# Different starts modulo 256 bytes for the operands of four groups of matmuls

## What was changed

All operands keep their shape, their content and their order of use; only addresses change. With all distances taken modulo 256 bytes (start of the stationary operand's tile less that of the moving one, worked out from the shapes and paddings; the tile slices add multiples of 256):

| matmul | line | before | after |
|---|---|---|---|
| scores: qs, ks | L734 | 0 | 64 |
| expert gate and up: w, xt | L822 | 0 | 64, 128, 192 (three buffers of w) |
| expert down: slot_hs, w | L809 | 0 | 192, 128, 64 |
| output projection: out_t, wo | L764 | 64 | 160, 192, 224, 32 (four tiles) |
| k, q, gate, up from the first batch buffer: weights, xnt0 | L696, L780 | 192 | 192 |
| the same from the second: weights, xnt1 | L696, L780 | 192 | 160 |
| v: xnt0 / xnt1, wv | L709 | 64 / 64 | 64 / 96 |
| weigh: v, probs_t | L748 | 0 | 0 |

The rows for xnt0 take it that its start is already at 192 modulo 256, so that its skip is empty.

```diff
@@ -51,7 +51,8 @@
 DMA = 16
 GROUP = 2
 ZERO_COLS = 512
-FLEX_AT = 229344 - 32 * 1024
+LINE = 256
+FLEX_AT = 229344 - 32 * 1024 - 192
 FIRST_SCATTER = 15
 
 
@@ -65,6 +66,13 @@
 
 
 DOWN_COLS = slice(2 * WPART, 3 * WPART)
+
+
+def skip_to(nc, stack, name, phase):
+
+    past = (phase - (nc.sbuf_base + 31) // 32 * 32) % LINE
+    if past:
+        stack.enter_context(nc.sbuf_tensor("skip_" + name, [P, past // 4], F32))
 
 
 def stage_a(nc, ins, dram, keep):
@@ -349,12 +357,18 @@
 
         xnt = keep["xnt"]
         ks = [[sb(f"ks{r}{hl}", [P, T], F32R) for hl in range(HALVES)] for r in range(2)]
+        skip_to(nc, ctx, "qs", 32)
         qs = [[sb(f"qs{r}{hl}", [P, T], F32R) for hl in range(HALVES)] for r in range(2)]
         v = [sb(f"v{r}", [P, QT, 2 * P]) for r in range(2)]
         probs, probs_at = keep["probs"], keep["probs_at"]
         moved = nc.alloc_sbuf_tensor_at("d_probs_moved", [P, QT, 2, T], F32R, offset=probs_at)
         probs_t = {3: sb("probs_t3", [P, 2, 4, P]), 1: sb("probs_t1", [P, 2, 2, P]), 20: sb("probs_t20", [P, 2, 4, P])}
-        out_t = [[sb(f"out_t{r}{hl}", [P, GROUP, T], F32R) for hl in range(HALVES)] for r in range(2)]
+        out_t = []
+        for r in range(2):
+            out_t.append([])
+            for hl in range(HALVES):
+                skip_to(nc, ctx, f"out_t{r}{hl}", (32, 64, 96, 160)[2 * r + hl])
+                out_t[r].append(sb(f"out_t{r}{hl}", [P, GROUP, T], F32R))
         bias = sb("bias", [P, QT, 2])
         total = {31: sb("total31", [P, 4]), 20: sb("total20", [P, 4])}
         inverse = {31: sb("inverse31", [P, 4]), 20: sb("inverse20", [P, 4])}
@@ -365,7 +379,8 @@
         hs = sb("hs", [P, HALVES, T], F32R)
         def flex(name, shape, dt, at):
 
-            return nc.alloc_sbuf_tensor_at("d_" + name, shape, dt, offset=FLEX_AT + at * 256)
+            shift = 0 if at < 32 else 64 if at < 56 else 128 if at < 80 else 192
+            return nc.alloc_sbuf_tensor_at("d_" + name, shape, dt, offset=FLEX_AT + at * 256 + shift)
 
         rows = [flex(f"rows{r}", [P, QT, D], F32, 16 * r) for r in range(2)]
         xt = flex("xt", [P, HALVES, KD, SLOT_TILE], F32R, 0)
@@ -395,7 +410,7 @@
         tile_start = flex("tile_start", [P, SLOT_TILES], F32, 121)
         expert = flex("expert", [P, SLOT_TILES], F32, 123)
         small = {name: nc.alloc_sbuf_tensor_at("d_" + name, [P, E], I32 if name.endswith("_i") else F32,
-                                               offset=FLEX_AT + 125 * 256 + 64 * n)
+                                               offset=FLEX_AT + 125 * 256 + 192 + 64 * n)
                  for n, name in enumerate(("rank_i", "rank_of_e", "padded_i", "padded", "ends", "offset", "row_i", "row"))}
         assert nc.sbuf_base <= FLEX_AT, nc.sbuf_base
         ring = [ctx.enter_context(nc.psum_tensor(f"d_bank{n}", [P, T], F32)) for n in range(8)]
@@ -1422,7 +1437,10 @@
             "slot": [sb(f"slot{n}", [P, TT], I32) for n in range(2)],
             "weight_row": sb("weight_row", [P, SLOT_TILES], I32),
         }
-        keep["xnt"] = [sb(f"d_xnt{r}", [P, HALVES, KD, T], F32R) for r in range(2)]
+        keep["xnt"] = []
+        for r in range(2):
+            skip_to(nc, ctx, f"xnt{r}", 192 + 32 * r)
+            keep["xnt"].append(sb(f"d_xnt{r}", [P, HALVES, KD, T], F32R))
         keep["probs_at"] = nc.sbuf_base
         keep["probs"] = sb("d_probs", [P, QT, 2, T])
         keep["wo_in"] = nc.alloc_sbuf_tensor_at("wo_in", [P, PAIRS, D], F32, offset=keep["probs_at"])
```

## What the kernel has to compute

```python
x = L0_attn_x                       # [16, 512, 256], float32
xn = layernorm(x)
# attention, 16 heads of 64, causal
q, k, v = (einsum('btd,hdk->bhtk', xn, W) for W in (Wq, Wk, Wv))
wei = softmax(causal(einsum('bhqk,bhsk->bhqs', q, k) * 64 ** -0.5))
attn = (wei @ v).reshape(16, 512, 1024) @ Wo + bo
# mixture of experts: 16 experts, hidden width 128, the best 2 per token, and a shared one
r = sigmoid(xn @ gate_w + gate_b)
val, idx = top_k(r, 2);  val = val / val.sum(-1)
mlp = lambda x, wg, wu, wd: (silu(x @ wg) * (x @ wu)) @ wd
out = x + attn + xn + mlp(xn, shared) + sum_j val[j] * mlp(xn, expert[idx[j]])
```

## The kernel as it stood

| | |
|---|---|
| time, median of 3 runs | 1892.07 us |
| span of the profiled execution | 1890.5 us |
| TensorE matmul, busy | 1844.1 us (98%), 20422 matmuls |
| TensorE weight load, busy | 1675.4 us (89%) |
| VectorE / ScalarE / GpSimd, busy | 74% / 65% / 53% |
| 60 to 500 us: TensorE busy of 440 us | 433.6 us, granted clock 1.00 |
| 900 to 1300 us: TensorE busy of 400 us | 398.6 us, granted clock 1.00 |

### Its profile

How to read it: one execution, slowest core, us unless ns; L and a number is a source line. 1 busy time by engine, 2 the same in 40 slices (tenths; PEclk the granted TensorE clock), 3 DMA queues, 4 the chain that set the end, 5 groups by cost and what they waited for, 6 DMA issues and landing times.

```text
span 1890.5 us, 53361 instructions
## 1 busy us (share of the span) xinstructions
PE 1844.1 (98%) x20422; PEld 1675.4 (89%) x20422; DVE 1399.4 (74%) x4092; ACT 1228.5 (65%) x3354; POOL 1003.3 (53%) x1506
## 2 busy tenths in 40 slices
PE   5899999999999999999999999999999999999998
PEld 2489899999999998999999999999999999998987
DVE  7688887777777776666766776676676788788886
ACT  4566666666676666666666666666666666666664
POOL 0144437786767763343343333433442767776774
PEclk9999999999999999999999999999999999999999
DMA  9645302434343422445455445446443132323222
GB/s 262 217 169 187 133 23 69 148 101 149 116 143 111 148 72 96 140 158 184 146 163 177 153 153 195 147 147 194 155 145 105 57 114 87 107 89 102 88 75 65
DMA packets 158603, 249.91 MB, mean 132 GB/s; under 512 B 27280, under 2 KB 112528, under 8 KB 158352
## 3 DMA queue, kind: packets, MB, share of 16 engines
q1 hardware_dynamic: 134688, 150.79, 24.2%
q0 software_dynamic: 23664, 95.70, 15.8%
HBM read 151.54 MB, written 94.90 MB: 130 GB/s over the span
## 4 chain that ended last, share of the span: by engine, by line
PE 93%; DMA 1%; DVE 0%; ACT 0%; POOL 0%; issue 0%; SPq 0%; POOLq 0%; DVEq 0%
PE d_bank L696 19%; PE d_bank L748 15%; PE d_bank L734 13%; PE d_bank L723 12%; PE d_bank L709 9%; PE d_bank L764 9%; PE d_bank L822 6%; PE d_bank L809 3%; PE d_bank L780 2%; PE d_bank L832 2%; DMA d_x<-queued_rows 1%; PE d_bank L769 1%; PE d_bank L791 1%; POOL d_probs L1351 0%; ACT d_probs L893 0%
## 5 line engine op out<-in xcount | busy, mean ns | idle before, releaser
L1351 POOL TENSOR_SCALAR d_probs<-d_probs,d_inverse 128x512 f32<-128x512 f32 (+3 forms) x1024 | 551.2, 553 | 689.6 <-DVE d_inverse L1028 689.3
L893 ACT ACTIVATE d_probs<-d_probs,d_bias 128x512 f32<-128x512 f32 (+3 forms) x1024 | 562.7, 552 | 154.2 <-DVE d_bias L1022 154.2
L1022 DVE CUSTOM_DVE_ANT_0 d_probs<-d_bank,mask 128x512 f32<-128x512 f32 (+3 forms) x1024 | 430.0, 485 | 1.5 <-PE d_bank L734 1.4
L696 PE MATMUL d_bank<-d_xnt,wqk_all 128*128 128x512 f32 x1536 | 404.4, 399 | 0.6 <-PEq L146 0.6
L696 PEld LDWEIGHTS d_bank<-d_xnt,wqk_all 128*128 128x128 f32 x1536 | 271.1, 188 | 51.2 <-issue 0.7
L748 PE MATMUL d_bank<-d_probs_t,d_v 128*64 128x128 f32 x5120 | 307.8, 275 | 0.1
L748 PEld LDWEIGHTS d_bank<-d_probs_t,d_v 128*64 128x64 f32 x5120 | 276.9, 137 | 16.8 <-issue 5.0
L734 PE MATMUL d_bank<-d_ks,d_qs 64*128 64x512 f32 (+3 forms) x3072 | 273.3, 323 | 4.7 <-issue 3.0
L734 PEld LDWEIGHTS d_bank<-d_ks,d_qs 64*128 64x128 f32 x3072 | 241.0, 186 | 21.0 <-issue 4.5
L723 PEld LDWEIGHTS d_bank<-ident_r,d_probs_moved 64*128 64x128 f32 x5120 | 221.0, 135 | 26.0 <-issue 26.0
L723 PE MATMUL d_bank<-ident_r,d_probs_moved 64*128 64x64 f32 x5120 | 235.4, 245 | 3.6 <-POOL d_probs L1351 3.5
(11 more groups left out here) (126 smaller groups left out, 2162.9 us busy)
## 6 DMA issues: line engine op xcount, KB each, us to landing
queued_rows<-d_zeros SPq DMA_DIRECT2D x79, 256.0 KB, 2.4
d_x<-queued_rows SPq DMA_DIRECT2D x79, 256.0 KB, 3.9
routed_rows<-d_y SPq DMA_DIRECT2D x79, 256.0 KB, 2.8
expert_rows<-d_w SPq DMA_DIRECT2D x32, 384.0 KB, 3.1
a_x_in<-in_L_attn_x SPq DMA_DIRECT2D x16, 512.0 KB, 8.3
xn_rows<-a_xn SPq DMA_DIRECT2D x16, 512.0 KB, 4.9
d_normal<-xn_rows SPq DMA_DIRECT2D x32, 256.0 KB, 3.3
d_base<-in_L_attn_x SPq DMA_DIRECT2D x32, 256.0 KB
```

Of the source, the lines that this page charges most:

```text
L696: last = pe.matmul(to[:, :], wqk[:, n % PAIRS, "qk".index(kind), wa, k, :], xnt[n // PAIRS % 2][:, xb, k, :], start=first, stop=(k == KD - ...
L893: act.activation(part, part, ACT.Exp, bias=bias[:, i, h:h + 1], scale=-1.0, accum_out=total[which][:, at % 4:at % 4 + 1]).then_inc(exp_don ...
L1022: dve.tensor_tensor_reduce(out=probs[:, i, h, 0:cols], in0=bank(f"s{fill}", u, h)[:, at * P:at * P + cols], in1=mask[:, T - cols:T], scale ...
L1351: pool.tensor_scalar(part, part, inverse[which][:, at % 4:at % 4 + 1], 1.0, ALU.mult, ALU.mult).then_inc(norm_done, 1)
```

## A guess before measuring

TensorE was taken as the bound. Experts (4.7 us and 5.2 us) plus scores (nothing to 15 us) gave 10 to 25 us; 14 us was taken, the scores being uncertain, so 1878 us, range 1859 to 1894 us.

## Measured

Run time stayed within half a per cent, up by 0.25%.

The changed kernel takes 1897.59 us (median of nine runs) against 1893.07 us for the kernel before in the same comparison: a ratio of 1.0025, with a 95% interval of 1.0016 to 1.0035. By the ratio that is 4.7 us slower, where 14 us less had been forecast. (A ratio is estimated from all runs of a comparison and is close to, but not exactly, the quotient of the two medians.)

A forecast was written before the change was run, and what follows sets the result against it.

The forecast's parts named there:

- The step that failed: Output projection and second batch buffer: never at distance 0, so nothing was expected from moving them.
- the products that were to stay: Output projection and products reading the second batch buffer: never at distance 0, so no change was expected.
- those that were to gain: Expert matmuls (4.7 us at L822, 5.2 us at L809) and scores (15 us, or nothing if the halves hide it).
- The prediction's own case for a slower kernel: Second-buffer projections, output projection: starts 32 bytes off cost 13 us, scores give nothing; 1895 us; slower had chance 0.14.
- The experts: Expert matmuls L822 and L809: falling to v's level saves 948 x 5 ns = 4.7 us and 474 x 11 ns = 5.2 us.
- The 11 ns by which down's mean stood above v's: Expert down, L809: difference of means to v taken as the cost of distance 0; 474 x 11 ns = 5.2 us.
- The scores: Score matmuls at distance 0: 5 ns for each of 3072 would give 15 us, nothing if the halves hide it.
- TensorE bounds the kernel: Whole kernel: TensorE holds 93% of the chain that ended last, so every nanosecond between two matmul starts counts.

## Looking back

### Why the prediction was wrong

- **The main cause.** The kernel became 4.7 us slower because the change moved two groups of operands that had lain well, at a distance of 64 bytes modulo 256 from their weights (start of the stationary tile less that of the moving one): the second batch buffer, which holds the normalised rows of the odd batches (to 96 for v, and from 192 to 160 for q and k, where the weights are the stationary operand), and the four tiles of attention output that the output projection reads (to 160, 192, 224 and 32). Moved alone in the kernel before, the second buffer made it 0.31% slower (interval 0.22 to 0.40%), with v, the projection that has the buffer as its stationary operand, at 115.3 ns from one matmul's start to the next in the even batches and 119.0 ns in the odd ones. With that buffer put back, the changed kernel was at 1.0013 of the time before, and with the output tiles put back too at 0.9982. The two moves together turn a gain of 0.18% into a loss of 0.25%. That the place of these tiles is the cause is shown; for v, 64 is the best of the three distances tried; which distance is good for the output tiles the runs do not settle.
- **The step that failed** was this: "the output projection and the second batch buffer were never at distance 0, so I expect nothing there". It took 0 to be the one bad distance and all others to be alike. The traces show otherwise: from start to start, v takes 115.3 ns at 64, 118.2 ns at 96 and 119.8 ns at 128. The expert gate and up takes 120.0 ns at 0, and 116.2, 119.1 and 117.8 ns at 64, 128 and 192. By the changes of these gaps, times the counts, the products that were to stay lost 8.7 us, and those that were to gain gained 3.7 us.
- **The prediction's own case for a slower kernel** named the right place, the second buffer and the output tiles, but the wrong mechanism: it blamed starts that are 32 bytes off a multiple of 64. That its 1895 us came near the 1897.6 us measured is luck. With every tile ahead of the expert part started 32 bytes later, at unchanged distances, the time stayed within -0.07 and +0.13% and v at 278 ns a matmul; with the second buffer on a multiple of 64, at a distance of 128, the loss stayed (1.0029). Starts alone do not make this loss.
- **The experts were mis-sized.** The forecast was 9.9 us, of which 4.7 us for gate and up and 5.2 us for down. Measured were 2.2 and 0.6 us. Gate and up fell by 2.3 ns instead of 5: by 3.8 ns with the weight buffer at 64, but by 0.9 and 2.2 ns with the two that came to lie at 128 and 192. The 11 ns by which down's mean stood above v's were not the distance: the first gap of its six took 159 ns before and 160 ns after, and only the others moved, by 1 to 2 ns on the mean.
- **The scores were mis-sized most.** They were to give up to 15 us if each of 3072 matmuls gained 5 ns. A unit's 24 matmuls took 2057 ns before and 2049 ns after: 8 ns times 128 units is 1 us. Going from a distance of 0 to one of 64 between qs and ks gave no more than that; other distances were not tried. The prediction had also read 1.97 us as the time of 24 matmuls, 82 ns each: the row is of 23, and a matmul takes 86 ns. That reading is not a term of its sum.
- **What held:** TensorE bounds the kernel, so gaps between matmul starts turn into time. The changes of the gaps add to 5.0 us where the ratio gives 4.7 us, and in all seven kernels, each profiled once, such sums agree with the measured differences within their intervals. The tiles at distance 0 did cost something, and moving them away paid.

### What to carry to other kernels

Where TensorE streams without waits, as here, the SBUF addresses of its operands can be worth some tenths of a per cent, and a product that already lies well can lose as much as one that lies badly can gain. So move only the tiles whose gaps are above those of a like product, and pad behind them so that every later tile keeps its start; a skip in the middle of an allocation moves everything after it. To judge such a move, compare start-to-start gaps of two buffers within one execution (an even and an odd batch): differences of 3 ns a matmul are plain there, while the total needs many runs.

### What the runs showed of the hardware that was not expected

- The cost of a matmul of 128x128 against 256 columns depends on where its operands lie relative to each other: 113.4 ns at the best positions of v, and up to 125.7 ns at single positions with the buffer at a distance of 128. Shifting all operands of v together by 32 bytes changed nothing (198.1 and 198.0 us busy).
- The partner seems to be also the next matmul's stationary operand. The changed kernel with the second batch buffer alone put back, and the one with the output tiles put back too, differ, modulo 256, only in the output tiles. The last of a unit's q matmuls has the same operands of its own in both, and the output projection that follows loads an output tile as weights. With all four tiles at 192 the gap of this q matmul is 231 ns. With the tiles moved it is 237.5 ns before the second pair, whose tile that is loaded first lies at 96, and stays at 231 ns before the first pair, where that tile lies at 32; this holds in the even and in the odd batches. The Trainium skill says on its page "TensorE: Matmul & The Clock Gate", section "Step-by-step: what each phase is for", that "Loading the next tile's weights doesn't steal SBUF read bandwidth from the running matmul." The trace differs here by these 6.5 ns, and the measurement decides. The good distances at this seam are not those within a matmul: less the start of the q matmul's moving operand (192), the next weights lie at 0 and at 96 modulo 256 in the cheap cases and at 160 in the dear one.
- The distance modulo 256 between the two operands is not all. The first expert buffer took 116.2 ns in one kernel and 117.8 ns in another at the same distance, with both operands 32 bytes earlier. The output projection lost 0.6 us when only the second batch buffer moved and its own tiles kept their starts modulo 256. And q and k in the even batches, whose operands did not move, lost 0.9 us in the changed kernel. Whether other engines' accesses to moved tiles play a part was not tried, and stays open.
